# Delta rule: squares, closing norm, output transposes and lower products in other slots

### Which function is being tuned?

```python
S = S * exp(g_t)
kv = einsum('bhk,bhkv->bhv', k_t, S)
delta = (v_t - kv) * b_t
S = S + k_t * delta
o = einsum('bhk,bhkv->bhv', q_t, S)
...
o = rmsnorm(o, o_norm_w) * silu(gate)          # per head of 128
x = x + o.reshape(b, t, VAL_DIM) @ Wo
x = gelu(layernorm(x) @ W2 + b2) + x           # and a closing layernorm outside
```

### What does the change do?

ScalarE's squares of the last output tile and of the queries and keys move from slot 5 to slot 6; VectorE's `lengths_o` moves behind the merges of slot 6, and `lengths` from slot 6 to 7. The closing sum and norm move from slots 9 and 10 to 2 and 4, and GpSimd's power for them ahead of the other powers. The scaling of the outputs is done head by head in slots 7 and 8, each with its own count. The output's transposes use two banks in turn (`SIDE` and the second `FRONT` bank), and stand in slots 9 and 10 alone. The products for `nAT` come before those for `QD`, and the blocks are sent on the count of the former. `norm2`, `rms`, `lengths_u` and `decay_keys(2)` go one or two slots later.

```diff
+        TURN_O = (SIDE, FRONT[1], SIDE, FRONT[1])
 ...
                 def send_blocks(pair, b):
-                    sp.wait_ge(s["qd"], b * TT + 2 * pair + 2)
+                    sp.wait_ge(s["na"], b * TT + 2 * pair + 2)
 ...
 # GpSimd's period
                     if here:
                         invert_blocks(0, b)
+                    if end:
+                        power(b - 2, var[1][:], rstd[1][:], "tl_var", 2, "tl_rstd", TT)
 ...
-                    if end:
-                        power(b - 2, var[1][:], rstd[1][:], "tl_var", 2, "tl_rstd", TT)
 # VectorE
                 def products(pair, b):
                     wait, done = waiter(dve, b)
-                    for t in (2 * pair, 2 * pair + 1):
-                        i = t % 2
-                        wait("kk", t + 1)
+                    made = lambda i, k: bank[KKB[i][k]][:].rearrange("p (w n j) -> p w n j", w=2, n=H2)
+                    for i in range(2):
+                        wait("kk", 2 * pair + i + 1)
                         for k in range(2):
-                            made = bank[KKB[i][k]][:].rearrange("p (w n j) -> p w n j", w=2, n=H2)
-                            stt(nAT[:, i, k::2, :], made[:, 0, :, :], -1.0, DT_[i][:, k::2, :], ALU.mult, ALU.mult)
-                            ins = tt(QD[t][:, k::2, :], made[:, 1, :, :], DT_[i][:, k::2, :], ALU.mult)
+                            ins = stt(nAT[:, i, k::2, :], made(i, k)[:, 0, :, :], -1.0, DT_[i][:, k::2, :], ALU.mult, ALU.mult)
+                        done("na", 2 * pair + i + 1, ins)
+                    for i in range(2):
+                        t = 2 * pair + i
+                        for k in range(2):
+                            ins = tt(QD[t][:, k::2, :], made(i, k)[:, 1, :, :], DT_[i][:, k::2, :], ALU.mult)
                         done("qd", t + 1, ins)
 ...
-                        if slot == 6 and past:
-                            lengths_o(b - 1)
 ...
+                        if slot == 2 and end:
+                            last_sum(b - 2)
 ...
+                        if slot == 4 and end:
+                            last_norm(b - 2)
 ...
                         if slot == 6 and past:
+                            lengths_o(b - 1)
                             gated(1, b - 1)
-                        if slot == 6 and front:
+                        if slot == 7 and front:
                             lengths(b + 1)
-                        if slot == 9 and end:
-                            last_sum(b - 2)
-                        if slot == 10 and end:
-                            last_norm(b - 2)
 ...
-                        if slot == 10 and ln:
+                        if slot == 11 and ln:
                             norm2(b + 2)
 ...
 # ScalarE
-                def unit_o(b):
+                def unit_o(h, b):
 ...
-                    for h in range(DH):
-                        for t in range(TT):
-                            part = o[:, t, h * VD:(h + 1) * VD]
-                            ins = a_op(part, part, ACT.Copy, scale=orr[:, t * DH + h:t * DH + h + 1])
-                    done("og", 1, ins)
+                    for t in range(TT):
+                        part = o[:, t, h * VD:(h + 1) * VD]
+                        ins = a_op(part, part, ACT.Copy, scale=orr[:, t * DH + h:t * DH + h + 1])
+                    done("og", h + 1, ins)
 ...
-                    done("oTe", c + 1, copy(y[:, c, :], bank[SIDE][:]))
+                    done("oTe", c + 1, copy(y[:, c, :], bank[TURN_O[c]][:]))
 ...
+                        if past and slot == 6:
+                            squares(3, b - 1)
+                        if front and slot == 6:
+                            squares_qk(b + 1)
+                        if past and slot in (7, 8):
+                            unit_o(2 * slot - 14, b - 1)
                         if front and slot < NP_:
                             tap(slot, b + 1)
+                        if past and slot in (7, 8):
+                            unit_o(2 * slot - 13, b - 1)
 ...
-                        if past and slot in (3, 5):
-                            squares(2 if slot == 3 else 3, b - 1)
+                        if past and slot == 3:
+                            squares(2, b - 1)
 ...
-                        if past and slot == 8:
-                            unit_o(b - 1)
-                        if here and slot in (9, 11):
-                            decay_keys(2 if slot == 9 else 3, b)
-                        if front and slot == 5:
-                            squares_qk(b + 1)
-                        if ln and slot == 11:
-                            lengths_u(b + 2)
+                        if here and slot == 11:
+                            decay_keys(2, b)
+                            decay_keys(3, b)
 ...
+                        if ln and slot == 12:
+                            lengths_u(b + 2)
 # TensorE
                 def turn_o(c, b):
                     wait, _ = waiter(pe, b)
-                    wait("oTe", c) if c else wait("og", 1)
+                    wait("og", c + 1)
+                    if c >= 2:
+                        wait("oTe", c - 1)
                     for t in range(TT):
-                        ins = tp(bank[SIDE][:, tokens(t)], o[:, t, c * P:(c + 1) * P], ident[:])
+                        ins = tp(bank[TURN_O[c]][:, tokens(t)], o[:, t, c * P:(c + 1) * P], ident[:])
 ...
-                        if past and slot in (10, 11):
-                            turn_o(2 * slot - 19, b - 1)
 ...
+                        if front and slot == 9:
+                            rates(b + 1)
+                        if past and slot == 9:
+                            if here:
+                                pe.wait_ge(s["qd"], b * TT + TT)
+                            turn_o(0, b - 1)
                         if front and 2 <= slot <= NP_ + 1:
                             to_tokens(slot - 2, b + 1)
 ...
                         if past and slot in (9, 10):
-                            if slot == 9 and here:
-                                pe.wait_ge(s["qd"], b * TT + TT)
-                            turn_o(2 * slot - 18, b - 1)
+                            if slot == 9 and front:
+                                pe.wait_ge(s["te"], (b + 2) * NP_)
+                            for c in ((1,) if slot == 9 else (2, 3)):
+                                turn_o(c, b - 1)
```

More of the change, by code:

```diff
@@ L1438, in delta_rule @@
                    te=NP_, ab_ps=1, ab=1, beta=1, abs=2, g_in=1, a=1, am=1, l2v=1, l2r=1, qn=1, kb=1, kc=1, vb=2, bk=6, qkT=6,
-                   gp=TT, gt=TT, aB=TT, DT=TT, kk=TT, qd=TT, kd=TT, gs=1, gx=1, gb=1, rst=TT,
+                   gp=TT, gt=TT, aB=TT, DT=TT, kk=TT, na=TT, qd=TT, kd=TT, gs=1, gx=1, gb=1, rst=TT,
                    z=INV, T=MERGED, ut=INV, U=INV, y=INV, Ye=INV, Uf=TT, vmade=2, S=TT + 1, ks=TT, R=TT, qse=TT, dl=TT, de=TT, su=TT,
-                   op=TT, o=TT, osq=TT, ov=1, orr=1, og=1, oT=DH, oTe=DH, en=2, xe=2, tl_var=2, tl_rstd=2, n2=1, xa=1, n2T=2,
+                   op=TT, o=TT, osq=TT, ov=1, orr=1, og=DH, oT=DH, oTe=DH, en=2, xe=2, tl_var=2, tl_rstd=2, n2=1, xa=1, n2T=2,
                    h2T=2, y2=2, yb=2, ge=1, x3=1)
@@ L1936, in period @@
                             rates(0, b + 1)
-                        if slot == 10 and ln:
-                            norm2(b + 2)
                         if slot == 11 and front:
@@ L1943, in period @@
                             residual(0, b - 1)
+                        if slot == 11 and ln:
+                            norm2(b + 2)
                         if slot == 12 and past:
                             residual(1, b - 1)
-                        if slot == 12 and ln:
-                            rms(0, b + 2)
                         if slot == 13 and past:
@@ L1952, in period @@
                             values_beta(0, b + 1, w)
+                        if slot == 13 and ln:
+                            rms(0, b + 2)
+                        if slot == 14 and front:
+                            values_beta(1, b + 1, w)
                         if slot == 14 and ln:
                             rms(1, b + 2)
-                        if slot == 14 and front:
-                            values_beta(1, b + 1, w)
                         if slot == 15 and past:
@@ L2108, in period @@
                             restart(pair, b)
-                        if past and slot in (10, 11):
-                            turned_o(2 * slot - 19, b - 1)
                         if here and lv >= BASE:
@@ L2129, in period @@
                             gelu(b - 2)
+                        if past and slot == 6:
[4 more added lines that the diff above has]
+                            unit_o(2 * slot - 14, b - 1)
                         if front and slot < NP_:
                             tap(slot, b + 1)
+                        if past and slot in (7, 8):
+                            unit_o(2 * slot - 13, b - 1)
```

(16 more changed lines are left out.)

### What does the profiler show before the change?

One profiled execution on the slowest core, in us unless ns is written; L12 is line 12 of the kernel. 1 busy time (PEld: TensorE's weight loads), 2 busy tenths in 40 slices (PEclk: granted clock), 3 DMA queues, 4 the chain that ended last, 5 costly groups with the idle time before them and its releaser, 6 DMA issues. The chain is left out here.

```text
span 4864.4 us, 70557 instructions
## 1 busy us (share of the span) xinstructions
PE 4192.1 (86%) x23232; PEld 3019.3 (62%) x23232; DVE 2493.1 (51%) x5484; ACT 2016.5 (41%) x4116; POOL 1058.2 (22%) x1655
## 2 busy tenths in 40 slices
PE   6888877889999999995678888888888888868998
PEld 3555555466666666663467667666766666745666
DVE  6888886532222222222766776666676666531111
ACT  5656663111222211121455555555555555532222
POOL 0111112011111111112333333333333332210000
PEclk8888987899999999997788998989898888889999
DMA  1101000431111111112111111111111110002111
GB/s 32 40 27 35 31 28 25 115 113 43 44 55 52 52 55 44 43 56 75 34 36 35 40 41 40 40 40 40 39 41 40 41 40 23 18 16 82 52 56 47
DMA packets 211808, 219.60 MB, mean 45 GB/s; under 512 B 97860, under 2 KB 177476, under 8 KB 211524
## 3 DMA queue, kind: packets, MB, share of 16 engines
q1 hardware_dynamic: 186452, 139.56, 9.6%
q0 software_dynamic: 25088, 76.83, 5.4%
HBM read 146.85 MB, written 69.99 MB: 45 GB/s over the span
## 5 line engine op out<-in xcount | busy, mean ns | idle before, releaser
L483 PE MATMUL moe_o<-moe_wout,moe_hT 128*128 128x256 f32 x2560 | 563.0, 381 | 24.7 <-DVE moe_hT L511 24.7
L500 ACT ACTIVATE moe_rel<-moe_fc 128x512 f32<-128x512 f32 x320 | 191.1, 597 | 917.4 <-PE moe_fc L472 917.4
L472 PE MATMUL moe_fc<-moe_xT,moe_win 128*128 128x512 f32 x1280 | 558.1, 594 | 2.7 <-DMA moe_win<-in_moe_w 2.7
L483 PEld LDWEIGHTS moe_o<-moe_wout,moe_hT 128*128 128x128 f32 x2560 | 483.3, 190 | 97.9 <-issue 34.0
L472 PEld LDWEIGHTS moe_fc<-moe_xT,moe_win 128*128 128x128 f32 x1280 | 244.0, 191 | 293.4 <-issue 291.1
L511 DVE TENSOR_TENSOR moe_hT<-moe_rel 128x512 f32<-128x512 f32 x320 | 221.3, 692 | 353.0 <-ACT moe_rel L500 353.0
L515 DVE COPY moe_osb<-moe_o 128x512 f32<-128x512 f32 x80 | 51.5, 685 | 573.3 <-PE moe_o L483 573.3
L1723 DVE SCALAR_TENSOR_TENSOR gdr_y<-gdr_bank,gdr_cw,gdr_y 128x511 f32<-128x511 f32 (+2 forms) x384 | 287.3, 748 | 67.8 <-ACT gdr_y L1987 45.0
L2184 PE MATMUL gdr_bank<-gdr_hT,gdr_wqkv 128*128 128x512 f32 x512 | 281.7, 678 | 21.9 <-ACT gdr_qk L2002 16.4
L635 PE MATMUL ffn_fc<-ffn_xT,ffn_win 128*128 128x512 f32 x512 | 224.6, 597 | 2.5 <-DMA ffn_win<-ffn_w 2.5
L646 PE MATMUL ffn_o<-ffn_wout,ffn_hT 128*128 128x256 f32 x1024 | 225.2, 381 | 0.0
(11 more groups left out here) (383 smaller groups left out, 8561.9 us busy)
## 6 DMA issues: line engine op xcount, KB each, us to landing
slots_out<-moe_osb POOLq DMA_DIRECT2D x40, 512.0 KB, 3.4
ffn_xin<-mixed_rows SPq DMA_DIRECT2D x17, 512.0 KB, 3.8
gla_xp<-in_xT_rows SPq DMA_DIRECT2D x16, 512.0 KB, 4.6
gla_xres<-in_x_rows SPq DMA_DIRECT2D x16, 512.0 KB, 3.9
token_rows<-gla_x POOLq DMA_DIRECT2D x16, 512.0 KB, 3.4
rt_W<-in_fc_b SPq DMA_DIRECT2D x32, 256.0 KB, 3.3
rt_W<-in_fc_aT SPq DMA_DIRECT2D x32, 256.0 KB, 3.3
moe_win<-in_moe_w SPq DMA_DIRECT2D x8, 1024.0 KB, 4.9
```

Of the source, the lines that this page charges most:

```text
L472: ins = nc.tensor.matmul(fc_ps[m % 4][:], win[:, c, m * P:(m + 1) * P], xT[:, c, :], start=(c == 0), stop=(c == DT - 1))
L483: ins = nc.tensor.matmul(o_ps[t // 2][:, t % 2, :], hT[:, k, t * P:(t + 1) * P], wout[:, k, :], start=(k == 0), stop=(k == FT - 1))
L500: nc.scalar.activation(rel[:, m % 4, :], fc_ps[m % 4][:], ACT.Relu).then_inc(relu_done, 1)
```

### How fast was the old version?

| what | value |
|---|---|
| median of 3 runs | 4865.22 us (4859.02 to 4866.01) |
| profiled execution: its own time | 4866.08 us |
| profiled execution: span in the trace | 4864.4 us |
| busy share of the span, TensorE / VectorE / ScalarE / GpSimd | 86% / 51% / 41% / 22% |
| mean granted TensorE clock | 0.908 |
| block loads of the delta rule, first and last (32 in all) | 2367.8 and 4262.3 us |

### What was predicted before the run?

The delta rule's 125.3 us period was taken as nearly a TensorE chain (110.6 busy); 3.4 + 2 + 3 + 1.2 - 2.5 = 7.1 us over 14 periods, 99 us, gave about 4766; predicted 4768 us, range 4705 to 4835.

### Did it help?

The kernel now needs 1.8% less time.

| | before | after |
|---|---|---|
| median | 4867.56 us (8 runs) | 4777.20 us (8 runs) |
| ratio | | 0.9815 (0.9805 to 0.9826) |
| span in the trace | 4864.4 us | 4782.5 us |
| first to last block load of the delta rule | 1894.5 us | 1814.7 us |
| mean granted clock | 0.908 | 0.922 |

The kernel became 90.4 us faster. The spans differ by 81.9 us, of which 79.8 lie between the first and the last block load: the gain is in the steady periods.

What follows compares the result with a forecast made beforehand.

Steps and rivals of the forecast that it cites:

- the clock behind the squares: Slot 5, the stretch of the wait for U: 13.36 us of TensorE work at clock 0.70, a gap less giving back 2 us.
- The squares: Slot 5: ScalarE's squares stand ahead of the copy of U; moved to idle slot 6, TensorE's 3.44 us wait should go.
- The outputs: Slots 9 and 10: scaling by head and a second bank for the transposes shorten their ping-pong, counted 3 us a period.
- The lower products first: Slot 4, TensorE's 2.62 us wait for the diagonal blocks' trip through memory: it starts about three products sooner, 1.2 us.
- The allowance of 2.5 us: Cost without a row: closing norm ahead of R in slots 2 to 4, squares of normed rows ahead of copies in 13.
- The ping-pong: Slots 9 and 10: four output transposes share one bank with ScalarE's copies; 8.69 us of TensorE work at clock 0.50.

### Why was the prediction right?

The main cause of the 90 us is the move of ScalarE's two squares from slot 5 to slot 6. Made alone on the kernel before, it took the time from 4867.7 to 4786.8 us, 81 us; taken out of the changed kernel, it left 4858.2 us, a loss of 81.

The forecast was 4768 us (a sum of 7.1 us in each of 14 periods, 99 us) and 4777.2 us was measured (90.4 us, 6.5 a period by the same count). Undone one by one, the parts are worth 81 (squares), 39 (outputs), 8 or nothing (products) and -36 us (closing norm), 84 to 92 in sum. That the sum came so near is in part luck: the clock behind the squares was undersized by 2.5 us a period, and against that stood 1.5 us a period that the forecast did not have and its 1.2 us for the lower products, which are not shown.

- The squares: forecast 3.4 us of wait and 2 us of clock, 5.4 a period or 76 us; measured 81. The wait was right: with the squares alone moved, TensorE's waits for U fell from 27.5 to 1.5 us in eight periods, and the idle time of the period's first half (slots 0 to 7) fell by 3.3 us. The clock was undersized: the same matmuls took 4.5 us less (54.1 to 49.6 us), not 2. Against that stood a cost that the forecast had not seen: the second half of the period (slots 8 to 15) grew by 1.5 us. VectorE's reduction of 2.29 us, moved along, then stands ahead of the lower products of slot 8, and TensorE's wait for the convolution behind them grew from 25.7 to 38.7 us in eight periods. That the one brings the other is read from their order in the trace, not tried by itself.
- The outputs, scaled by head and turned through two banks: forecast 3 us a period, 42 us; with them as before the kernel took 4816.3 us, 39 more. The size was right and the reason half right. The ping-pong went, 46.8 us of waits, but the second transpose got a wait of up to 3.8 us of its own, 48.0 us in all, for a copy of ScalarE that stands behind the scalings by head; and the wait of the output projection grew from 5.5 to 32.1 us. What was won is clock: of the 2.4 us by which the second half of the period is shorter than with the outputs as before, 2.0 are TensorE's busy time on nearly the same matmuls.
- The lower products first: forecast 1.2 us a period, 17 us. The block load came 6.46 us behind the first lower product (3360.37 to 3366.83) in place of 7.69, as forecast, and TensorE's waits for T fell from 29.5 to 6.3 us in all. But with the products mixed again the kernel took 4785.3 us, 8 us more and within the interval: TensorE then waited for T where it otherwise waited for VectorE's merge one slot later. Whether the earlier trip is worth more without that wait for the merge is not shown.
- The allowance of 2.5 us against it: with the closing sum and norm and GpSimd's power for them back where they were the kernel took 4740.9 us, so their move costs 36 us, 2.6 a period. That the size fits is luck, since the allowance came from no row, and its path was wrong: the forecast had the norm delay R in slots 2 to 4, but TensorE's waits for R were 16.0 us in eight periods with the norm moved and 17.6 with it back. What went with the norm back were the waits for the merge of T in slot 5, 14.3 us in eight periods. The other half of the allowance, ScalarE's squares of the normed rows ahead of the copies, showed no cost: with these and the other later steps back where they were the kernel took 4781.2 us.

The closing norm costs time because of what stands behind it on VectorE. The runs moved the sum, the norm and GpSimd's power back together, so that it is the norm is read from the trace alone. VectorE's timeline after, slot 4 up to the merge:

```profile
3327.65 1.23 DVE L1852 TENSOR_TENSOR gdr_o<-gdr_o,gdr_gt 128x1024 f32<-128x1024 f32 x1 [0.19 <-DVE gdr_y L1724]
...
3331.25 1.38 DVE L95 TENSOR_SCALAR gdr_x<-gdr_n,gdr_agg,gdr_rstd 128x256 f32<-128x256 f32 x4 [0.31 <-issue]
3332.67 1.43 DVE L1840 SCALAR_TENSOR_TENSOR gdr_S<-gdr_S,gdr_gam,gdr_bank 64x128 f32<-64x128 f32 x4
3334.13 0.69 DVE L1843 TENSOR_TENSOR gdr_o<-gdr_bank,gdr_QSe 128x512 f32<-128x512 f32 x1
3334.95 2.31 DVE L1724 SCALAR_TENSOR_TENSOR gdr_y<-gdr_bank,gdr_cw,gdr_y 128x511 f32<-128x511 f32 x3
...
3337.43 0.44 DVE L1822 COPY_PREDICATED gdr_T<-gdr_level,gdr_bank 128x256 f32<-128x256 int32 x1
```

From the norm to the merge VectorE pauses for no more than 0.16 us. The merge begins 9.78 us behind the product with the gate (3327.65 to 3337.43); with the norm back in slot 10 it was 7.95 us (3304.29 to 3312.24), and TensorE did not wait. Here TensorE waits 2.15 us for the merge (at 3337.92), and then the window of 13.58 us behind that wait has the clock at 0.50:

```profile
3337.92:3351.50 13.58, 13.58 (x53) 11.41 (x54) 7.24 (x19) 7.76 (x18) 3.83 (x2) 0.50 0.11 39
```

TensorE is busy for all of that window. At the full clock the next period's first half was 6.2 us shorter with nearly the same matmuls (54.4 against 60.6 us). The clock fell behind this wait in two of eight periods; with the norm back it was 1.00 in all eight first halves.

The Trainium skill describes on the page "TensorE: Matmul & The Clock Gate", in the section "HAM oscillation — how this bites in real kernels", a kernel whose waits of some 3 to 5 us for DMA send the clock back to its lower level, so that the next matmuls start slow. The trace agrees in what can follow a wait, with 0.50 of 2.4 GHz, but here the wait was shorter, 2.15 us, and in another period the same wait left the clock at 1.00.

### What carries over to other kernels?

Where TensorE is the chain, look at what the engine ahead of its next operand does first in program order: work of some 3 us that nobody needs yet, moved one slot into that engine's idle time, was worth 81 us here. Price a wait of TensorE by the wait and by the busy time behind it at the lower clock, which was the larger of the two (4.5 against 3.3 us a period). And check what moves along: of the five parts one, the closing norm, cost 36 us, and the trace shows it in VectorE's queue just ahead of the merge that TensorE waits for.

### What did the runs show of the hardware that was not expected?

- The same wait of 2.15 us for the merge sent the clock to 0.50 in one period (the next matmuls took 1.11 us, first half 60.6 us) and left it at full in another (0.66 us, first half 55.9 us). So two kinds of period stand side by side in one run, some 5 to 6 us apart. With the closing norm back and that wait gone (1.8 us a period) the first half was 3.9 us shorter in the mean, 2.0 of them busy time.

```profile
3102.75 0.66 PE L2309 MATMUL gdr_bank<-gdr_ident,gdr_T 128*128 128x128 f32 x4 [2.15 <-DVE gdr_T L1822]
```

- How the waits lie can matter beside their sum. Waits of 3.38, 2.18, 1.23, 0.73 and 0.67 us in slots 9 to 12 (outputs as before) went with 54.4 us of busy TensorE in the second half of the period; waits of 1.12, 3.75 and 2.35 us (changed kernel) with 52.4, for nearly the same matmuls. The idle time was nearly equal (10.2 and 9.9 us), the clock was not (0.88 and 0.90). Two kernels are all that shows this.
